# Six dense matmuls between the token embedding and the q projection of a two-layer vision tower

## The chip, the cores and the metric

The kernel runs as one program on the eight cores of one Trainium2 chip. The cores form two dies of four and exchange nothing: each has its own four images, and the weights are the same for all. The metric is the device time of the slowest core in microseconds. Each core has a matrix engine (TensorE, PE in the profile; its weight loads are PEld), a vector engine (VectorE, DVE), a scalar engine (ScalarE, ACT), GpSimd (POOL) and a queue engine (SyncE, SP) that starts every transfer here.

## The reference

Of 32 images of 96x96 pixels in three channels, each is cut into 36 patches of 768 values. A matrix maps a patch to a token of 256 values; a class token is put in front and a position embedding is added, so an image has 37 tokens. Two layers follow, in float32:

```python
h = tok(x, W, b, cls_token, pos_embedding)          # (32, 37, 256)
h = layernorm(h + attn0(h))                         # 16 heads of 16, causal
h = layernorm(h + moe(h))                           # 8 experts, top 2, capacity
h = layernorm(h + attn1(h))                         # 16 heads of 64, causal
h = layernorm(h + bitlinear_ffn(h))                 # ternary weights, 8-bit activations
```

What matters here is the very first stretch: `tokens = patches @ W.T + b`, and then `q = h @ q_heads.T`, `k = h @ k_heads.T`, `v = h @ v_heads.T` and the scores of the first attention.

## The kernel before, in words

A core works on four images as two pairs (`PAIRS = 2`). Every engine has an order of work written out by hand, one list of calls per engine, and the engines meet at semaphores. PSUM is used as eight banks of 128x512 float32; the table `FILLINGS` (lines 65 to 77) says which bank each product fills and in which order, and `claim` (line 299) makes TensorE wait until the bank's last content has been read.

TensorE's list begins at line 639. It waits for a block of ones, runs `warm_up` (line 381, 72 small bf16 matmuls into bank 7) and then `embed` (line 388). The patches and the embedding matrix come in four transfers (`CHUNKS`, line 46), and the matmuls of a chunk wait for its transfer. The products of the two halves of the token width stand in banks 0 and 1. VectorE reads them in `keep_h0t` (line 909), adds the position embedding and writes `h0t`; before that it has to wait for the constants, whose transfer SP starts behind the four chunks (line 333), and to prepare them (lines 1166 to 1172). TensorE meanwhile stands at the wait of line 403 in `project0`. Behind it in TensorE's order are q0 and k0 (16 matmul records, as a float32 product shows as two), values0 (8), the masks (4), the scores of q against k (64 small ones, `psum<-k_of,q`), four more masks, the turned scores (64, `psum<-q_of,k`), then two rounds of `max_flip` and `less_max`, and `mix0`, the first product with the values (`psum<-v,pt`). VectorE's `row_max` and `keep_nmax` and ScalarE's copies and exponentials stand between these.

`keep_warm` (line 376) is a helper that exists already: it runs n bf16 matmuls of a 128x128 block of ones against 512 columns of ones, into a bank whose content nobody reads. It stands at four places of the second layer's last part (lines 732 to 741). Bank 7, to which `warm_up` writes, is claimed for real work first by the scores of the first attention (`("s0", 1, 6, 7)`, line 66).

The weights of later stages stream in all through this stretch, started by SP without waits up to line 342; line 345 waits for the token products.

Of the kernel before, what the change touches and what calls it, by code (L numbers as in the profile page):

```python
# [41 lines left out]
WARM_UP = 72  # L42
WARM_COLUMNS = 64
WARM_NOPS = 60

CHUNKS = (2, 2, 1, 1)
CHUNK_AT = tuple(sum(CHUNKS[:i]) for i in range(len(CHUNKS) + 1))
# [35 lines left out]
def vit_tower(nc, consts, xw, qk0w, v0w, o0w, we, qk1w, v1w, o1w, wg, wu, wd, out):  # L83
    ctx = ExitStack()
    with ctx:
# [137 lines left out]
        banks = [psum[:, i, :] for i in range(8)]  # L223
# [75 lines left out]
        def claim(pe, kind, n=0):  # L299

            want = FILLINGS[len(claimed)]
            assert want[0:2] == (kind, n), f"{kind} {n} out of order"
            claimed.append((kind, n))
            for held in dict.fromkeys(h for i in want[2:] for h in holders[i]):
                pe.wait_ge(*drained_when(*held))
            for i in want[2:]:
                holders[i] = [(kind, n)]
            return bank_of(kind, n)
# [8 lines left out]
        def packed(x):  # L317
            return x.rearrange("p (i s) -> p i s", s=SLOT)[:, :, 0:S]
# [41 lines left out]
        def _(pe):  # L360
            def mm(o, l, r, first=True, last=True):
                return nc.tensor.matmul(o, l, r, start=first, stop=last)  # L362
# [13 lines left out]
            def keep_warm(n, bank):  # L376

                for _ in range(n):
                    mm(bank[:, :].rearrange("p (r n) -> p r n", r=4), ones_b[:, :], ones_b[:, :].unsqueeze(1).to_broadcast([128, 4, 128]))

            def warm_up():

                for _ in range(WARM_UP):
                    mm(banks[7][0:32, 0:WARM_COLUMNS], few_ones[:, :], ones_b[:, 0:WARM_COLUMNS])
                for _ in range(WARM_NOPS):
                    pe.nop(nofuse=True)

            def embed():

                ps = [claim(pe, "tok", m) for m in range(KD)]  # L390
                for i in range(len(CHUNKS)):
                    pe.wait_ge(w_in[f"xw{i}"], 16)
                    for m in range(KD):
                        for k in range(CHUNK_AT[i], CHUNK_AT[i + 1]):
                            last = mm(ps[m][:, 0:T], tokw_t[:, k, m * 128:(m + 1) * 128], x_in[:, k, :], k == 0, k == KP - 1)
                            if k == KP - 1:
                                last.then_inc(full["tok"], 1)

            def project0(kind, at):
                ps = claim(pe, kind)  # L400
                pe.wait_ge(w_in[kind], 16)
                for k in range(KD):
                    pe.wait_ge(drained["tok"], k + 1)
                    for m in range(KD):

                        c = at + m * 128
                        last = mm(ps[:, m * T:(m + 1) * T].rearrange("p (i s) -> p i s", s=S), qk0w_t[:, k, c:c + 128],
                                  packed(h0t[:, k, :]), k == 0 and m == 0, k == KD - 1 and m == KD - 1)
                last.then_inc(full[kind], 1)
# [229 lines left out]
            pe.wait_ge(ones_b_ready, 2)  # L639
            warm_up()  # L640
            embed()
            project0("q0", 0)
            project0("k0", D)
            values0(0)
# [802 lines left out]
```

## Time and profile before

| | |
|---|---|
| median of 3 runs | 128.44 us (127.87 to 130.06) |
| the profiled execution's own time | 128.2 us |
| its span on the slowest core (core 5) | 126.3 us |
| spans of the other seven cores | 120.6 to 122.3 us |
| PE busy on core 5 | 97.9 us (77%) |
| DVE, ACT, POOL busy on core 5 | 64.7, 44.2, 31.7 us |
| mean granted TensorE clock, by core | 0.853 to 0.892 |

The span runs from the first to the last instruction of a core; the time of an execution holds about 1.9 us besides. A granted clock of 1.00 is the upper of TensorE's two levels (2.4 GHz), 0.50 the lower (1.2 GHz). "issue" is time in which an engine waited for nothing that the profile shows. The profile traces all eight cores of one execution, so one and the same stretch can be read eight times, with transfers that land at different times.

### The profile page before, as it was taken

What the parts mean: (1) busy time and instruction counts of PE and PEld (TensorE: products, weight loads), DVE (VectorE), ACT (ScalarE), POOL (GpSimd) and SP (SyncE); (2) the same over time, 40 slices, a digit from 0 to 9 for tenths busy, and PEclk for the clock granted to TensorE, in tenths of its full rate; (3) what the DMA queues carried; (4) which work ended last, traced back from release to release, by engine and by line L of the source; (5) the groups of instructions that cost most, each with busy time, mean ns of one, the idle gap of its engine ahead of it and who ended that gap; (6) DMA issues with size and microseconds to landing.
All of it is one profiled execution on the core that took longest, in us unless ns stands there. A gap on an engine that the chain in (4) does not pass through costs nothing.

```text
span 126.3 us, 2774 instructions; the slowest of 8 cores (120.6 to 126.3 us)
## 1 busy us (share of the span) xinstructions
PE 97.9 (77%) x1134; PEld 74.9 (59%) x1134; DVE 64.7 (51%) x167; ACT 44.2 (35%) x76; POOL 31.7 (25%) x51
## 2 busy tenths in 40 slices
PE   6863992779998498724999597999999796699730
PEld 6752971239995174503777496887667795344520
DVE  0004340221121579999858770273346436879981
ACT  4000440042015201369339886157411201278200
POOL 6000033000002499644120300003900002730031
PEclk9999998555555558997699959999999999999995
DMA  4989999970000027399500000000000000000002
GB/s 125 204 210 372 285 283 359 340 283 8 0 0 0 0 36 296 130 272 389 213 0 0 0 0 3 5 5 0 5 0 0 5 0 0 0 5 5 0 0 83
DMA packets 3693, 12.38 MB, mean 98 GB/s; under 512 B 352, under 2 KB 1504, under 8 KB 3040
## 3 DMA queue, kind: packets, MB, share of 16 engines
q1 hardware_dynamic: 3680, 12.20, 29.8%
q8 instruction: 9, 0.15, 0.4%
q14 instruction: 4, 0.03, 0.1%
HBM read 11.94 MB, written 0.26 MB: 97 GB/s over the span
## 4 chain that ended last, share of the span: by engine, by line
PE 56%; DVE 18%; issue 9%; DMA 7%; ACT 5%; POOL 2%; SPq 1%; POOLq 1%; DVEq 0%
PE psum L362 51%; DMA cst<-in_consts 7%; DVE gap L996 4%; PE psum L372 3%; DVE chosen L1009 2%; SPq L332 1%; DVE nmax_t L933 1%; DVE hmax L1099 1%; DVE we_lo L983 1%; ACT space_vo L824 1%; PE psum L465 1%; ACT we_hi L750 1%; DVE h L964 1%; ACT space_xw L750 1%; POOL rstd L1300 1%
## 5 line engine op out<-in xcount | busy, mean ns | idle before, releaser
L1306 POOL TENSOR_TENSOR we_lo<-space_we,we_hi 128x1024 fp32r<-128x1024 f32 x4 | 9.3, 2358 | 15.2 <-ACT we_hi L750 15.2
L1298 POOL TENSOR_SCALAR var_eps<-mv 101x1 f32<-101x1 f32 x8 | 1.7, 218 | 44.9 <-DVE mv L959 40.8
L362 PE MATMUL psum<-h2t,space_qk 128*128 128x148 f32 x64 | 10.6, 328 | 0.5 <-ACT h2t L750 0.5
L362 PEld LDWEIGHTS psum<-h2t,space_qk 128*128 128x128 f32 x64 | 9.9, 220 | 1.2 <-issue 0.7
L362 PE MATMUL psum<-space_xw 64*37 64x37 f32 (+1 forms) x280 | 7.3, 208 | 2.7 <-DMA space_xw<-in_xw 1.8
L362 PEld LDWEIGHTS psum<-space_xw 64*37 64x37 f32 (+1 forms) x280 | 5.9, 118 | 4.5 <-DMA space_xw<-in_xw 2.5
L944 DVE RECIPROCAL rsum<-psum 101x4 f32<-101x4 f32 (+1 forms) x10 | 1.9, 194 | 12.8 <-PE psum L362 12.7
L1306 POOL TENSOR_TENSOR o1w_lo<-space_vo,o1w_hi 128x1024 fp32r<-128x1024 f32 x2 | 4.7, 2373 | 14.7 <-ACT o1w_hi L750 14.7
L362 PE MATMUL psum<-we_hi,h1t_hi 128*101 128x512 f32 x16 | 7.9, 491 | 0.0
L362 PEld LDWEIGHTS psum<-v,pt 37*64 37x64 f32 x128 | 7.0, 222 | 1.2 <-issue 1.2
L933 DVE TENSOR_TENSOR nmax_t<-psum,cst 64x592 f32<-64x592 f32 x4 | 3.1, 766 | 8.9 <-PE psum L465 8.9
L362 PE MATMUL psum<-we_lo,h1t_hi 128*101 128x512 f32 x16 | 7.4, 462 | 0.0
L362 PE MATMUL psum<-we_hi,h1t_lo 128*101 128x512 f32 x16 | 7.2, 453 | 0.0
L362 PE MATMUL psum<-v,pt 37*64 37x17 f32 x128 | 7.2, 266 | 0.0
L926 DVE TENSOR_REDUCE nmax<-psum 101x16 f32<-101x592 f32 x4 | 3.0, 772 | 7.5 <-PE psum L362 7.5
L362 PE MATMUL psum<-o1w_hi,we_hi 128*101 128x256 f32 x16 | 4.7, 296 | 2.1 <-DVE we_lo L983 2.1
L768 ACT ACTIVATE pt<-psum 101x592 f32<-101x592 f32 x4 | 2.7, 679 | 9.6 <-PE psum L362 9.5
L750 ACT ACTIVATE space_xw<-psum 128x296 f32<-128x296 f32 x8 | 3.3, 416 | 6.3 <-PE psum L362 6.3
L1168 DVE TENSOR_SCALAR cst<-cst 128x36 f32<-128x36 f32 x2 | 0.5, 238 | 9.9 <-DMA cst<-in_consts 9.9
L1306 POOL TENSOR_TENSOR v1w_lo<-space_vo,v1w_hi 128x1024 fp32r<-128x1024 f32 x2 | 4.7, 2372 | 3.1 <-ACT v1w_hi L750 3.1
L750 ACT ACTIVATE we_hi<-psum 128x404 fp32r<-128x404 f32 x4 | 1.9, 506 | 9.6 <-PE psum L372 9.6
L362 PEld LDWEIGHTS psum<-space_w,pt 37*64 37x64 f32 x128 | 4.1, 134 | 1.8 <-issue 1.6
(173 smaller groups left out, 236.5 us busy)
## 6 DMA issues: line engine op xcount, KB each, us to landing
space_we<-in_we SPq DMA_DIRECT2D x4, 512.0 KB, 11.0
space_qk<-in_qk1w SPq DMA_DIRECT2D x2, 1024.0 KB, 13.9
space_vo<-in_v1w SPq DMA_DIRECT2D x1, 1024.0 KB, 14.9
space_xw<-in_wg SPq DMA_DIRECT2D x1, 1024.0 KB, 16.1
space_we<-in_wu SPq DMA_DIRECT2D x1, 1024.0 KB, 5.0
space_we<-in_wd SPq DMA_DIRECT2D x1, 1024.0 KB, 7.3
space_vo<-in_o1w SPq DMA_DIRECT2D x1, 1024.0 KB, 11.4
space_xw<-in_xw SPq DMA_DIRECT2D x2, 404.0 KB, 4.4
```

The source lines that it names most:

```text
L332: sp.dma_start(xw_t[:, c, :], xw[:, c, :]).then_inc(w_in[f"xw{i}"], 16)
L362: return nc.tensor.matmul(o, l, r, start=first, stop=last)
L372: last = nc.tensor.transpose(ps[0:size, i * step:i * step + GT], src[:, i * size:(i + 1) * size], (ident if id_ is None else id_)[0:GT, 0:GT])
L750: return nc.scalar.activation(o, i, ACT.Copy, scale=scale)
L768: nc.scalar.activation(pt[:, 2 * b:2 * b + 2, :, 0:S], half_banks(f"st{layer}", b), ACT.Exp).then_inc(drained[f"st{layer}"], 1)
L926: nc.vector.tensor_reduce(nmax[b][:, 0:64].rearrange("p (z x) -> p z x", z=2)[:, :, 0:4 * PAIRS], half_banks(f"s{layer}", b), AX.X, ALU.ma ...
L933: nc.vector.tensor_tensor(nmax_t[b][:, :, :, :], x.unsqueeze(2).to_broadcast([64, IMG, 4 * PAIRS, S]), pick_f[0:64].unsqueeze(1).unsqueeze ...
L944: nc.vector.reciprocal(rs, ps[:, :, width]).then_inc(rsum_ready[layer], 1)
L996: nc.vector.tensor_tensor(gap[g][:, :], top[g][:, 1:2], top[g][:, 0:1], ALU.subtract).then_inc(gap_ready, 1)
L1009: nc.vector.tensor_tensor(chosen[g][:, :], first[g][:, :], second[g][:, :], ALU.add).then_inc(chosen_ready, 1)
L1298: nc.gpsimd.tensor_scalar(var_eps[g][:, i:i + 1], mv[g][:, i, 1:2], EPS, None, ALU.add).then_inc(ln_shift[i], 1)
L1306: nc.gpsimd.tensor_tensor(parts[1][:, c], raw[:, c], parts[0][:, c].bitcast(F32), ALU.subtract).then_inc(lo_ready, 1)
```

## The change

A constant `WARM_Q = 6` and one call: behind `embed()` and ahead of `project0("q0", 0)`, `keep_warm(6, banks[7])`.

```diff
 WARM_NOPS = 60
+WARM_Q = 6
...
             warm_up()
             embed()
+            keep_warm(WARM_Q, banks[7])
             project0("q0", 0)
             project0("k0", D)
```

Six matmuls of 128x128 against 512 columns in bf16, each with its weight load, are put into TensorE's list; they wait for nothing and nobody waits for them. Every later instruction of TensorE moves back by twelve places in its program.

## Rows read from the trace of the kernel before

**Rows 1.** Spans and mean granted TensorE clock of four of the eight cores

```profile
core 0: 120.8 us, clock 0.878
core 1: 120.8 us, clock 0.879
...
core 5: 126.3 us, clock 0.853
core 6: 122.3 us, clock 0.876
```

**Rows 2.** Chain of waits on core 5, 9 to 28 us: start, us, what

```profile
2.58 8.41 DMA cst<-in_consts
...
12.01 0.23 DVE h0t L913
...
19.12 2.38 issue
```

**Rows 3.** Timeline, core 5, TensorE: start us, us, engine, line, operation, [idle before <-releaser]

```profile
9.71 0.77 PE L362 MATMUL psum<-space_xw 128*128 128x148 f32 x4 [0.54 <-DMA space_xw<-in_xw]
12.37 2.25 PE L362 MATMUL psum<-h0t,space_w 128*128 128x148 f32 x16 [1.89 <-DVE h0t L913]
14.46 1.89 PE L362 MATMUL psum<-space_w,h0t 128*101 128x256 f32 x8
...
18.48 0.64 PE L362 MATMUL psum<-q_of,k 32*37 32x74 f32 x25
21.50 1.24 PE L362 MATMUL psum<-q_of,k 32*37 32x74 f32 x39 [2.38 <-issue]
...
27.55 3.60 PE L362 MATMUL psum<-v,pt 37*64 37x17 f32 x64
```

**Rows 4.** Timeline, core 5, TensorE, the helper's dense matmuls near the end

```profile
110.70 0.59 PE L362 MATMUL psum<-ones_b 128*128 128x512 bf16 x2
...
113.78 1.89 PE L362 MATMUL psum<-ones_b 128*128 128x512 bf16 x8
```

**Rows 5.** Timeline, core 1, TensorE, 3 to 40 us

```profile
12.33 3.55 PE L362 MATMUL psum<-h0t,space_w 128*128 128x148 f32 x16 [1.51 <-DVE h0t L913]
15.68 2.31 PE L362 MATMUL psum<-space_w,h0t 128*101 128x256 f32 x8
...
20.11 1.08 PE L362 MATMUL psum<-q_of,k 32*37 32x74 f32 x64
21.13 0.31 PE L465 MATMUL psum<-cst,nmax 101*128 101x101 f32 x1
...
25.24 3.60 PE L362 MATMUL psum<-v,pt 37*64 37x17 f32 x64
```

**Rows 6.** Windows, core 0: start:end, length, busy us (records) of PE, PEld, DVE, ACT, POOL, granted clock, DMA share, GB/s

```profile
12.50:15.50 3.00, 3.00 (x15) 3.00 (x15) 0.00 (x0) 1.21 (x3) 0.00 (x0) 0.54 0.97 309
```

**Rows 7.** Windows, core 5, the same columns

```profile
21.00:24.50 3.50, 2.14 (x48) 1.38 (x48) 0.77 (x1) 0.00 (x0) 0.00 (x0) 0.50 0.96 348
58.50:62.00 3.50, 3.50 (x9) 2.47 (x10) 3.43 (x13) 2.56 (x6) 0.00 (x0) 0.51 0.89 359
```

**Rows 8.** Page, core 5: busy time of PE and PEld with instruction counts; granted clock in 40 slices

```profile
PE 97.9 (77%) x1134; PEld 74.9 (59%) x1134; DVE 64.7 (51%) x167; ACT 44.2 (35%) x76; POOL 31.7 (25%) x51
...
PEclk9999998555555558997699959999999999999995
```

**Rows 9.** Page, core 5, the instruction queue: packets, MB, share of 16 engines

```profile
q8 instruction: 9, 0.15, 0.4%
```

**Rows 10.** Transfers, core 5, 19 to 20 us: the same queue

```profile
q8 instruction: 1, 0.02, 6.0%
```

**Rows 11.** Transfers, core 1, 16 to 17 us: the same queue

```profile
q8 instruction: 1, 0.02, 5.9%
```

**Rows 12.** Timeline, core 7, TensorE, the q and k projections

```profile
12.22 3.92 PE L362 MATMUL psum<-h0t,space_w 128*128 128x148 f32 x16 [1.12 <-DVE h0t L913]
```

**Rows 13.** Timeline, core 6, TensorE, the first product with the values

```profile
23.62 3.48 PE L362 MATMUL psum<-v,pt 37*64 37x17 f32 x64
```

## The prediction

> **What bounds the kernel now.** I read the spans of the cores first, because the metric is the slowest core: one core stands alone at 126.3 us, four at 120.6 to 120.8 (two of them shown), core 6 at 122.3 [rows 1]. So an edit counts only as far as it reaches a core like core 5. Second, the chain of waits of core 5 around the change: the constants land, VectorE prepares them and writes h0t, TensorE starts q at 12.37, and at 19.12 comes 2.38 us of "issue" [rows 2]. Third, TensorE's timeline: it idles 1.89 us ahead of q, where the six matmuls go, and then again 2.38 us in the middle of one group of equal matmuls, after 25 of the 64 turned scores [rows 3]. Nothing changes in the program at that place, so no semaphore holds it; I read it as a wait for code. One packet of the instruction queue runs on core 5 between 19 and 20 us [rows 10], and TensorE goes on at 21.50. On core 1 that packet runs between 16 and 17 [rows 11], and there the 64 run without a break [rows 5].
>
> Fourth, the granted clock. On core 0 it is 0.54 from 12.5 to 15.5 [rows 6], so mostly the lower level, behind the idle time ahead of q; core 1 shows the same in its durations: q and k take 3.55 us against 2.25 on core 5, the values 2.31 against 1.89 [rows 3, 5]. That is 1.30 + 0.42 = 1.72 us which four cores pay (0, 1, 4 and 7) and cores 2, 3, 5 and 6 do not. Core 5 is at the upper level there and falls only at 21, behind the wait for code: 0.50 from 21.0 to 24.5 [rows 7], and slices 8 to 15 of the page stay there [rows 8].
>
> **The change part by part.**
>
> *The six matmuls themselves.* Two of the helper's take 0.59 us and eight 1.89 [rows 4], so one more costs (1.89 - 0.59) / 6 = 0.217, and six take 0.59 + 4 x 0.217 = 1.46 us at the upper level. The cover on core 5 is VectorE's work on constants and tokens: embedding ends at 9.71 + 0.77 = 10.48, q starts at 12.37, 1.89 us later [rows 3]. 10.48 + 1.46 = 11.94, so 0.43 is left and the cost is 0. Where the idle time is 1.12 us [rows 12], they could end 0.34 late. If the lower level ruled while they run, they would take at most twice 1.46 = 2.92, 1.03 late on core 5. If such a delay came, the wait for code is behind it: q moved back by less than 2.38 only shortens that wait. I take 0 on core 5; ends: 0 and +0.34 where there is no such wait.
>
> *What is queued behind them.* The wait of line 403 and everything after it on TensorE, by program order; no DMA, no semaphore, no other engine. The signal of the token products stands ahead of the six, so SP's wait of line 345, and with it the gate weights and qk1, is passed at the same time. Bank 7 is free until the masks. Nothing else: 0.
>
> *The clock in the projections.* On cores that fall there, 1.72 us go away if the six keep the level up. Bounds: 0 if they do not, 1.72 if they do. I take 1.72, for core 5 and the others with the level kept had TensorE busy in the same stretch. On core 5 itself it is 0: it was at the upper level already.
>
> The Trainium skill (TensorE: Matmul & The Clock Gate, "Why this matters for your kernels") advises to leave no long idle gaps between bursts of matmuls; by that rule alone each core that fell gains the whole 1.72. The rows agree on where the level fell, and say nothing of what such a core meets next.
>
> *What is late next.* The cores that gain reach the turned scores 1.72 earlier, core 1 at 20.11 - 1.72 = 18.39, and meet the wait for code that they had missed. On core 5 TensorE resumed 1.5 to 2.5 us after the packet started (19 to 20, then 21.50); for core 1 the same gives 17.5 to 19.5 for a packet at 16 to 17. I take 19.1 (a delay of 2.4 from 16.7). Then 45 matmuls remain at (21.13 - 20.11) / 64 = 16 ns, 0.72 us, and the flip comes at 19.8 instead of 21.13: 1.3 of the 1.72 stay. On a core whose code lands like core 5's nothing would stay. This cuts the gain of the faster cores to between 0 and 1.3.
>
> The Trainium skill (Runtime: NRT & Kernel Launch, "Instruction fetch mechanics") says that the code is streamed while the engine executes, and that crossing into the next block is mostly hidden. Here a row shows 2.38 us that are not hidden, so I go by the row; by the page the four cores would keep all of 1.72.
>
> *Twelve places in the program.* The page counts 9 packets of code and 2268 matmuls and loads [rows 8, 9], about 252 instructions a packet. From the stop back to the end of the embedding are 25 + 4 + 64 + 4 + 8 + 16 = 121 matmuls, 242 instructions without the waits. If the code is asked for one packet ahead, the request falls among the last few matmuls of the embedding, ahead of the six, and does not move. But the first instruction that needs it moves by twelve: TensorE stops after 19 turned scores, not 25, and 45 follow the wait, not 39. On core 5 six more at 1.24 / 39 = 32 ns are +0.19 us, on the chain. Ends: 0 and +0.19 if the request stays; if it stood behind the wait of line 403, the six would pull it ahead by up to 1.89, and the wait would shrink to 0.49.
>
> *Sum for core 5.* 126.3 + 0 + 0 + 0.19 = 126.5; the profiled execution took 128.2, of which 1.9 lie outside the span, so 128.4. The median of the runs shown is 128.44, 0.24 above that execution: 128.6 us.
>
> **After this stretch.** From the first product with the values to the end, core 5 takes 126.3 - 27.55 = 98.8 us, core 6 122.3 - 23.62 = 98.7, core 1 120.8 - 25.24 = 95.6 [rows 1, 3, 5, 13]. That difference of 3.2 is not work: on core 5 the clock falls again, to 0.51 at 58.5 to 62.0 [rows 7], and once more in slice 24 [rows 8]. So the place of the falls later on decides more than this gap, and a small shift of the work against them can add or remove 3.2 us. A shift of 0.19 on core 5 is small; one of 1.3 on core 1 is not, and can eat what it gained.
>
> **The rivals.**
>
> *The gain lands (14%).* In other executions the slowest core may be one that falls in the projections. Then it loses 1.72 less whatever of it the code takes: 128.4 - 1.7 = 126.7 us. For: four of eight cores fall. Against: those four are the four fastest.
>
> *The request for code is pulled ahead (8%).* If it stands behind line 403, core 5 gains 1.89 - 0.19 = 1.7: 126.7 again. The count above speaks against it by a handful of instructions only.
>
> *The late falls go (8%).* The slowest cores move so that their rest takes 95.6 in place of 98.8: 128.6 - 3.2 = 125.4 us. For: four cores show it. Against: the work of core 5 moves by 0.19 only.
>
> *Slower (9%): the wait for code costs the clock.* Cores kept at the upper level now stop at the turned scores, as core 5 does, and the level falls there: core 6, which stayed up, reached the product with the values at 23.62, core 5 at 27.55, and 6.05 after resuming. A core that joins with a late packet and the 3.2 us of later falls on top of core 5's own time ends at 128.6 + 3.2 = 131.8. It decides when the slowest core meets one pair of falls more than now; cores 0 and 1 show that they have room of 5.5 us before they count, so it has to be a core like 5.
>
> *It does not do what it says (8%).* The level falls in spite of the six; the time is that of before, 128.4 to 128.6.
>
> **How the numbers follow.** My forecast, 128.6 us, has 53%. A measurement of this kernel tells 2% from no change: under 125.9 or over 131.0. The cases at 126.7 and the one without effect lie within it. Faster: the 8% of the late falls and 1% of the rest. Slower: 9%. Same: 82%. The range takes in 126.7 less 0.1 and, above, the runs shown (to 130.06) plus 0.2: 126.6 to 130.2; the cases at 125.4 and 131.8 are left out, 17%.
>
> **What would show it.** Right: cores with 2.3 us for q and k on all eight; an issue wait after 19 turned scores on most, also on those that ran through before; the slowest core still one with a late packet and falls in the expert stage. Wrong: q starting later than 0.2 after h0t; the packet moved ahead by a microsecond or more; the slowest core's q and k shrinking from 3.6 to 2.3; or a slowest core that rests 95.6 us behind its product with the values.

## The result and the profile after

The changed kernel took **124.05 us** (median of 4 runs, 123.08 to 124.12) beside 128.37 us of the kernel before (4 runs on the same chip, 127.87 to 130.06): a ratio of 0.967, with a 95% interval of 0.964 to 0.971. It is faster by 4.3 us. The prediction of 128.6 us (126.6 to 130.2) was wrong, and its range missed. Some executions of every kernel here run some per cent longer with the cores of a die at a lower granted clock: the medians are over all executions, the ratios and the times called undisturbed leave those out, and no ratio is given where few remain.

The profiled execution of after took 124.01 us. Its spans and granted clocks by core, four of the eight, answer to [rows 1]:

```profile
core 0: 122.2 us, clock 0.863
core 1: 117.5 us, clock 0.905
...
core 3: 120.7 us, clock 0.874
...
core 5: 117.2 us, clock 0.904
```

All eight cores are shorter than the slowest of before, and core 5, which stood alone at 126.3, is now the shortest. The slowest, core 0, is read against it. First its page: the granted clock in 40 slices, and the instruction queue.

```profile
PEclk9999998555555579995999679999999999999995
...
q8 instruction: 9, 0.15, 0.5%
```

The number of packets of code is as before, and the shape of the clock nearly so: a long stretch at the lower level from slice 8 (to 14, before to 15), then short falls in slices 19 and 23 to 24 (before 19 to 20 and 24) [rows 8]. What differs is read around the start of the long stretch, on the timeline of TensorE on core 0 (start, us, operation, idle before):

```profile
9.58 0.77 PE L363 MATMUL psum<-space_xw 128*128 128x148 f32 x4 [0.49 <-DMA space_xw<-in_xw]
10.19 1.46 PE L363 MATMUL psum<-ones_b 128*128 128x512 bf16 x6
11.79 2.28 PE L363 MATMUL psum<-h0t,space_w 128*128 128x148 f32 x16
...
17.93 1.08 PE L363 MATMUL psum<-q_of,k 32*37 32x74 f32 x64
18.94 0.31 PE L466 MATMUL psum<-cst,nmax 101*128 101x101 f32 x1
20.11 0.94 PE L363 MATMUL psum<-nmax_t,ones 32*37 32x296 f32 x8 [0.86 <-DVE nmax_t L935]
...
23.41 3.60 PE L363 MATMUL psum<-v,pt 37*64 37x17 f32 x64
```

The six stand between the embedding and q and take 1.46 us. The 64 turned scores are one group, without the "issue" in their middle [rows 3]. What goes with it stands in the transfers of that core between 12 and 13 us: the packet of code that core 5 of before got between 19 and 20 [rows 10] has come already.

```profile
q8 instruction: 1, 0.02, 6.1%
```

It is so on all eight cores: this packet starts at 10.6 to 12.5 us, where it started at 16.7 to 19.2 before, and no core pauses. The slowest core's span, before (core 5) against after (core 0), splits like this:

| stretch | before | after | gain |
|---|---|---|---|
| to the start of q | 12.37 | 11.79 | 0.58 |
| q to the turned scores | 6.11 | 6.14 | 0.0 |
| turned scores to the first product with values | 9.07 | 5.48 | 3.59 |
| from there to the end | 98.75 | 98.8 | 0.0 |

The 0.58 is when the constants and the weights of q land, which differs from execution to execution: q starts at 11.3 to 11.8 us on the eight cores here, but at 11.7 to 12.1 on seven cores of a second profile of the same kernel, told below with its eighth (and between 11.3 and 13.2 over all other cores of this study). The 3.59 are the pause, 2.38, and 1.21 of slower matmuls behind it. The granted clock shows these on core 0, in the same windows as [rows 6, 7] (columns as there):

```profile
12.50:15.50 3.00, 3.00 (x21) 2.66 (x20) 1.33 (x3) 1.60 (x4) 0.00 (x0) 1.00 0.98 311
21.00:24.50 3.50, 2.64 (x34) 1.46 (x31) 0.77 (x1) 1.63 (x3) 0.00 (x0) 0.50 1.03 304
```

In the projections core 0 is at 1.00 where it was at 0.54: the six kept the clock. From 21 on it is at the lower level, like core 5 of before, but by then it has the turned scores behind it and is at its second flip. The same place on core 1:

```profile
11.75 2.26 PE L363 MATMUL psum<-h0t,space_w 128*128 128x148 f32 x16
...
17.88 1.08 PE L363 MATMUL psum<-q_of,k 32*37 32x74 f32 x64
...
22.49 2.91 PE L363 MATMUL psum<-v,pt 37*64 37x17 f32 x64
```

q and k take 2.26 us here, against 3.55 in [rows 5], and the first product with the values starts 2.75 us earlier. So the change did two things: it kept the clock, as forecast, and it brought a packet of code forward by 5 to 8 us, which was not forecast. The experiments ask which of them made the time, and how the second came about.

### The profile page after: what moved, and what is told of

Its sections match the earlier page's. It is cut to its first block, busy times and chain, and to the rows that moved or that the text cites. A ratio compares the mean times of both kernels' runs of the same rounds, so it can differ in the third digit from the quotient of the medians.

```text
span 122.2 us, 2786 instructions; the slowest of 8 cores (117.2 to 122.2 us)
## 1 busy us (share of the span) xinstructions
PE 99.1 (81%) x1140; PEld 76.0 (62%) x1140; DVE 64.7 (53%) x167; ACT 44.3 (36%) x76; POOL 31.7 (26%) x51
## 4 chain that ended last, share of the span: by engine, by line
PE 56%; DVE 18%; DMA 7%; issue 7%; ACT 5%; POOL 2%; SPq 2%; POOLq 1%; DVEq 0%
PE psum L363 52%; DMA space_w<-in_qk0w 7%; DVE gap L998 4%; PE psum L373 3%; DVE chosen L1011 2%; SPq L333 1%; DVE nmax_t L935 1%; DVE hmax L1101 1%; DVE we_lo L985 1%; ACT space_vo L826 1%; ACT we_hi L752 1%; DVE h L966 1%; PE psum L466 1%; ACT space_xw L752 1%; POOL rstd L1302 1%
## 5 line engine op out<-in xcount | busy, mean ns | idle before, releaser
L363 PE MATMUL psum<-h2t,space_qk 128*128 128x148 f32 x64 | 10.6, 329 | 0.5 <-ACT h2t L752 0.5
L363 PE MATMUL psum<-space_xw 64*37 64x37 f32 (+1 forms) x280 | 7.9, 212 | 1.6 <-ACT space_xw L752 0.9
L363 PEld LDWEIGHTS psum<-space_xw 64*37 64x37 f32 (+1 forms) x280 | 6.7, 122 | 3.1 <-ACT space_xw L752 1.5
L363 PE MATMUL psum<-ones_b 128*128 128x512 bf16 x22 | 5.7, 379 | 0.0
```

## The experiments

In all of them "the packet" is the first packet of the instruction queue q8 in the span (a second one often follows between 18 and 24 us), "early" is a start up to 14.1 us and "late" one from 15.8 on; "the pause" is the issue wait inside the turned scores. Every profile gives both for eight cores, so even one execution has eight observations, though they share whatever is peculiar to it.

**The kernel before once more.** No edit.

> The kernel before, unchanged, for a second profile. Both theories: a code packet at 16 to 19 us on every core, a pause of 0.5 to 2.4 us after 25 turned scores on the cores that kept the upper clock, none or little on those that fell in the projections; slowest core 124 to 127 us. Open: whether q starts at 11.8 to 12.7 us again (then the 11.3 to 11.8 of the changed kernel belongs to the change) or at 11.3 to 11.8 (then it differs from one execution to the next).

It took 130.96 us beside 129.96 (median of 7). Two of its cores, on TensorE's timeline, first core 2 and in the second fence core 4:

```profile
20.32 0.64 PE L362 MATMUL psum<-q_of,k 32*37 32x74 f32 x25
24.11 1.25 PE L362 MATMUL psum<-q_of,k 32*37 32x74 f32 x39 [3.15 <-issue]
```

```profile
18.23 1.08 PE L362 MATMUL psum<-q_of,k 32*37 32x74 f32 x64
```

The pause is again after exactly 25 of 64, and it goes with the packet: the three cores whose packet came after 20 us pause for 2.97 to 3.54 us, the four at 16.7 to 18.2 for 0.3 or not at all. On core 4 the packet came at 11.31, the only early one of the eight; the other seven lie at 16.69 to 21.72. So the kernel before can have its code early too, and rarely does. Cores 2 and 6 had fallen in the projections and paused for 3.15 and 2.97 us all the same, which the expectation had ruled out.

**Filler ahead of the embedding instead of behind it.** Twelve instructions more, none in the idle gap.

```diff
-WARM_UP = 72
+WARM_UP = 78
```

> Only the code is shifted: 78 warm-up matmuls in place of 72 (twelve instructions more, ahead of the embedding), nothing in the gap. Theory C (the request for the next piece of code stands behind TensorE's wait for the tokens; twelve instructions more put it ahead of that wait): packet at 10 to 13 us on all cores, no pause in the turned scores, ratio 0.965 to 0.975 (124 to 125 us), though some cores still run the projections at the lower clock (3.6 us for q and k). Theory K (the kept clock is the gain): packet at 16 to 19, pause after 19 turned scores, ratio 1.00.

126.59 us, median of 4; the undisturbed ones were 126.29 and 126.03, where the kernel before on the same chip had 128.42, 128.57, 129.28 and 129.96 (mean 129.06). All eight packets are early, at 9.58 to 10.79, and there is no pause. Core 5:

```profile
12.65 4.31 PE L362 MATMUL psum<-h0t,space_w 128*128 128x148 f32 x16 [1.43 <-DMA space_w<-in_qk0w]
...
21.73 1.08 PE L362 MATMUL psum<-q_of,k 32*37 32x74 f32 x64
```

Nothing stands in the gap, and the clock falls in the projections, on seven of eight cores: q and k take 4.31 us on core 5. With the code in time and the clock lost, 129.06 becomes 126.16: about 2.9 us for the code alone, from four executions and two.

**The six in the gap, every later instruction at its old place.** What the six add, `warm_up` gives back.

```diff
-WARM_UP = 72
+WARM_UP = 66
+WARM_Q = 6
...
+            keep_warm(WARM_Q, banks[7])
```

> Only the work in the gap is changed: six dense matmuls there, 66 warm-up matmuls in place of 72, so every instruction from the q projection on has its old place in the program. Theory C: packet back at 16 to 19 us, pause after 25 turned scores on all cores, ratio 0.99 to 1.01. Theory K: ratio 0.965 to 0.975, q and k in 2.3 us on all cores. Both: no core falls in the projections.

124.74 us, median of 8; ratio 0.962 (0.954 to 0.971); undisturbed mean 124.53. The packets are early on all eight cores (11.9 to 14.0), without a pause, though q and everything behind it have the numbers that they had before. The expectation had the packet back at 16 to 19 here. So it is not the number of an instruction alone that decides when its code is fetched. Core 0's timeline:

```profile
12.09 2.18 PE L363 MATMUL psum<-h0t,space_w 128*128 128x148 f32 x16
...
18.12 1.08 PE L363 MATMUL psum<-q_of,k 32*37 32x74 f32 x64
```

Against the run with the filler ahead, which also had its code in time, the kept clock brings 126.16 - 124.53 = 1.6 us (two executions and five), near the 1.72 that the prediction read from [rows 3, 5].

**Two in place of six.** `WARM_Q = 2`, 0.59 us in the gap.

> Two dense matmuls in the gap in place of six: four instructions, 0.6 us. Theory C: if the request stands within the first four instructions behind the wait, packet at 10 to 13 us and ratio 0.965 to 0.975; if further behind, packet at 16 to 19, pause after 23 turned scores, ratio 1.00. Theory K: too little work to keep the clock on the cores that fall, ratio 0.99 to 1.00.

125.6 us, median of 4, undisturbed 124.58 and 124.45. All eight packets are early (11.2 to 11.9), no pause, no core fell in the projections. Two do what six do.

**The changed kernel again, and with the boundary pushed behind the wait.** The second takes twenty-four instructions out of `warm_up`, so that the boundary, the place where the next piece of code would be asked for, moves by as much: by the prediction's count from the last matmuls of the embedding to behind the wait for the tokens.

```diff
-WARM_UP = 72
+WARM_UP = 60
+WARM_Q = 6
...
+            keep_warm(WARM_Q, banks[7])
```

> The changed kernel itself, to stand beside the next ones on one chip. Theories C and K together (code request and kept clock both count, and the median falls by the sum): ratio 0.955 to 0.972, packet at 10.5 to 12.5 us, no pause, q and k in 2.3 us on all cores.

> Six dense matmuls in the gap and twelve warm-up matmuls fewer (60): what stands at the piece's boundary is now twelve instructions further back, inside the q projection, behind the wait for the tokens. Theory C: the request cannot come before the wait ends, so the packet is at 16 to 21 us again, TensorE pauses after 31 turned scores, and only the kept clock is left: ratio 0.985 to 1.00. Theory K: ratio 0.955 to 0.972 all the same.

The changed kernel: 125.36 us, median of 6, undisturbed 123.73 and 124.96, packets at 11.4 to 12.6. On its core 5 the last chunk of patches was late, and TensorE idled ahead of the six:

```profile
10.86 1.36 PE L363 MATMUL psum<-space_xw 128*128 128x148 f32 x4 [1.73 <-DMA space_xw<-in_xw]
12.00 2.56 PE L363 MATMUL psum<-ones_b 128*128 128x512 bf16 x6
14.40 1.80 PE L363 MATMUL psum<-h0t,space_w 128*128 128x148 f32 x13
```

At the lower level the six took 2.56 us. The tokens stood ready at 12.84, and q started only at 14.40: up to 1.56 us lost, on the core that was the slowest of that execution. That is the cost which the prediction bounded at 1.03 for core 5 of before; it is not always 0.

With 60: 129.6 us, median of 5, undisturbed 127.98 and 129.17, where the kernel before on the same chip had 128.66 as its only undisturbed one. All eight packets are late (17.43 to 20.23) and all eight cores pause, for 1.03 to 3.69 us. Core 0:

```profile
10.03 1.46 PE L363 MATMUL psum<-ones_b 128*128 128x512 bf16 x6
11.52 2.28 PE L363 MATMUL psum<-h0t,space_w 128*128 128x148 f32 x16
...
17.66 0.71 PE L363 MATMUL psum<-q_of,k 32*37 32x74 f32 x31
19.91 1.22 PE L363 MATMUL psum<-q_of,k 32*37 32x74 f32 x33 [1.54 <-issue]
...
25.93 3.60 PE L363 MATMUL psum<-v,pt 37*64 37x17 f32 x64
```

This is the test that decides. The six are there and keep the clock (q and k 2.2 to 2.3 us on all eight cores), q starts no later than before (11.5 to 12.6 us), and yet the time is about that of the kernel before, because TensorE arrives at the turned scores early and stands there until its code comes. The pause sits six matmuls further on, 31 in place of 25, exactly as the twelve instructions fewer say.

**Two instructions ahead.** `WARM_UP = 73`.

> One small warm-up matmul more than before, two instructions, no work in the gap. Theory C: if the boundary is at the first instruction behind the embedding, two instructions are enough: packet at 10 to 12 us on all cores, no pause, 126 to 127 us (ratio 0.97 to 0.98) as with 78. If it is further behind: packet at 16 to 21, ratio 1.00. Theory K: ratio 1.00.

129.38 us, median of 5, undisturbed 126.50. Two packets of eight are early (11.83, 12.21), six late (16.28 to 23.26). Core 6:

```profile
17.64 0.59 PE L362 MATMUL psum<-q_of,k 32*37 32x74 f32 x24
22.61 1.25 PE L362 MATMUL psum<-q_of,k 32*37 32x74 f32 x40 [4.37 <-issue]
```

The pause is now after 24, one matmul earlier, and may last 4.37 us. One more small matmul in `warm_up` is no remedy.

**Is it the other transfers?** A packet of code moves through the same engines as the weights. The gate weights and qk1, 2 MB, are held until q is done:

```diff
-            sp.wait_ge(full["tok"], KD)
+            sp.wait_ge(full["q0"], 1)
```

> The kernel before with one wait of SP changed: the loads of the gate weights and of qk1 (2 MB) start behind the q projection (about 13.5 us) and not behind the token products (10.4). Theory Q (the request is made at 10 to 12.5 us and its packet waits behind these 2 MB): packet at 11 to 14 us, no pause, 126 to 128 us. Theory L (the packet waits for other loads, or the request itself is late): packet at 15 us or later, pause after 25 turned scores, 128 to 131 us.

129.91 us, median of 6. One packet early (11.61), seven late (16.34 to 18.51), and five cores pause, for 0.51 to 1.64 us. It isn't these two megabytes alone. The next run holds v1w as well, and all three until the first scores are done:

```diff
-            sp.dma_start(v1w_raw, v1w).then_inc(w_in["v1"], 16)
...
-            sp.wait_ge(full["tok"], KD)
+            sp.wait_ge(full["s0"], 2)
+            sp.dma_start(v1w_raw, v1w).then_inc(w_in["v1"], 16)
```

> The kernel before, with the loads of v1w, the gate weights and qk1 (3 MB) moved behind the scores (about 21 us), so that only loads started before 9.2 us are under way. Theory L1 (the packet of code queues behind the weight loads): the loads under way end by about 15 us and the packet comes at 12.5 to 15; no pause, or below 0.5 us. Theory L2 (the request itself is made late): packet at 16 to 21 us whatever is loaded, pause after 25 turned scores as before.

129.9 us, median of 6, undisturbed 128.39; two packets early (11.64, 10.97), six at 17.02 to 18.88. The transfers that were left still filled the engines to 21 us, so this run did not make the quiet stretch that it was meant to make, and says nothing about it. The following one does: all weights behind those of q, k and v wait for the first scores (the stages behind then wait for their weights, so its total time can't be compared).

> The kernel before with all loads behind v0w (expert weights, o0w, v1w, gate weights, qk1) started behind the scores, so the transfer engines are free from about 11 us until then. The expert weights come late, so its total time tells nothing. Queue theory: packet at 12.4 to 14 us on all cores, no pause in the turned scores. Late-request theory: packet still at 15.5 to 18 us, within 1 us of being asked for.

Windows of core 5 (start:end, length, PE busy, granted clock, share of the transfer engines, GB/s), and in the second fence the packet of its instruction queue between 16 and 17 us:

```profile
12.00:13.00 1.00, 1.00 (x9) 1.00 0.01 2
13.00:14.00 1.00, 1.00 (x10) 1.00 0.00 0
14.00:15.00 1.00, 1.00 (x6) 1.00 0.00 0
15.00:16.00 1.00, 1.00 (x7) 1.00 0.00 0
16.00:17.00 1.00, 1.00 (x60) 1.00 0.07 16
```

```profile
q8 instruction: 1, 0.02, 7.0%
```

For four microseconds nothing is in the way of a packet, and none comes; it runs at 16.10. So on this core the load of the transfer engines is not what holds it, and the likely reading is that it is asked for late. But the load has a part too. Of the seven other packets six come at 10.41 to 14.03 and one at 15.82, so that six of eight are early where the kernel before and its kin with more load had 4 of 32, and only core 0 pauses, for 0.24 us. In the kernels with more load the late packets lie at 16.3 to 23.3, and the pauses reach 4.4 us. How much of a delay is a late request and how much is load, one execution can't say.

**Later gaps.** The changed kernel falls to the lower level again behind 21 us, and for a time between 56 and 62 and between 66 and 72. The helper was put into two waits of TensorE ahead of these stretches, first into one, then into both.

```diff
+            keep_warm(6, banks[2])       # ahead of h1_flip(0), second run only
...
+            keep_warm(12, banks[0])      # ahead of places(1)
```

> The changed kernel with twelve more dense matmuls (2.6 us at the upper clock) where TensorE waits 2.7 to 4.0 us for the second pair's choice of experts (places(1)). Theory P: on the slowest cores the clock falls in that wait and again near 68 us, and these falls make the rest from the product with the values to the end 98.7 us in place of 95.4; with the wait filled no core falls near 54 and 68 us, the spans draw together at 117 to 120 us, ratio to the kernel before 0.94 to 0.955. Rival: the falls move elsewhere or the filler delays the experts; ratio 0.965 to 0.98.

> As the one before, and six dense matmuls more while TensorE waits for the first pair's normalised tokens (h1_flip(0), 1.4 us idle). Theory P: the clock rises earlier, at 38 to 42 us, and the experts of the first pair run at the upper level; 0.5 to 1 us less than with the twelve alone. Rival: six take up to 2.6 us at the lower level, 1.2 us more than the idle time, and cost what they bring.

The first took 126.29 us, median of 4 (one undisturbed, 122.35), the second 125.58, median of 5 (undisturbed 124.32 and 124.69). On the same chip the kernel before had a median of 130.84 with nothing undisturbed, so there are no ratios. In the first, on core 3, twelve matmuls cover the gap:

```profile
48.67 2.76 PE L363 MATMUL psum<-ones_b 128*128 128x512 bf16 x12
51.66 0.18 PE L363 MATMUL psum<-chosen,before_b 101*101 101x8 bf16 x1 [0.23 <-DVE chosen L1012]
```

The windows of that core, 52 to 62 and 66 to 72 us (busy PE, granted clock, share, GB/s), first of this run and then of the changed kernel:

```profile
52.00:62.00 10.00, 9.24 (x46) 1.00 0.38 124
66.00:72.00 6.00, 5.32 (x158) 1.00 0.02 4
```

```profile
52.00:62.00 10.00, 9.05 (x39) 0.83 0.62 179
66.00:72.00 6.00, 5.91 (x33) 0.72 0.00 0
```

Yet the total hardly moves. In both traces four cores run slower behind these places. Core 3 of the second run, windows with the same columns as above:

```profile
75.00:115.00 40.00, 36.96 (x430) 0.81 0.01 2
```

The granted clock is 0.81 there, which is neither of the two levels, from about 70 to 120 us, on cores 2, 3, 6 and 7; in the first run it was cores 0, 1, 4 and 5. In the second run their spans are 121.7 to 122.5 us against 118.0 to 120.5 of the four others. This level can't be laid to the fillers: it stands over the same stretch in traces of kernels that have neither, as on core 6 of the run that holds the gate weights and qk1 until q is done:

```profile
75.00:115.00 40.00, 36.52 (x547) 0.81 0.01 2
```

So whether the two fillers are worth anything stays open; nothing beats the changed kernel beyond doubt. The same two with the later loads:

> The dense matmuls of all three places and the later loads together. If the later loads help beyond the code: below the kernel with both fillers by up to 0.5 us; if they only free a queue that nobody waits for: the same; if v1w or the gate weights now come late for their readers near 47 and 57 us: 1 to 3 us slower.

126.97 us, median of 5, all disturbed; packets at 10.82 to 11.88. No gain.

**What brings the request forward: number, place or time?** Three kernels with one profile each; the kernel before took 129.16 us in its one execution beside them. The first puts two *small* matmuls in the gap, as many instructions as two of the helper's but almost no time:

```diff
             embed()
+            for _ in range(2):
+                mm(banks[7][0:32, 0:WARM_COLUMNS], few_ones[:, :], ones_b[:, 0:WARM_COLUMNS])
```

> Two small matmuls (128x32 against 64 columns, 0.05 us each) in the gap: four instructions and no time. Place theory: packet at 10.5 to 12.5 us on all eight cores, no pause, though some cores fall in the projections. Time theory (the engine must be at work past the boundary for some 0.4 us before it meets the wait): packet at 16 to 22 us on most cores, pause after 23 turned scores.

```profile
10.55 0.23 PE L362 MATMUL psum<-ones_b,few_ones 128*32 128x64 bf16 x2
11.76 2.25 PE L362 MATMUL psum<-h0t,space_w 128*128 128x148 f32 x16 [0.98 <-DVE h0t L915]
...
17.87 1.08 PE L362 MATMUL psum<-q_of,k 32*37 32x74 f32 x64
```

126.51 us, median of 3. Core 0 above has 0.23 us of filler and 0.98 us of waiting behind it, and its code is early, as on all eight (10.85 to 12.61); cores 2 and 4 fell in the projections. The second has the same four instructions ahead of the embedding, `WARM_UP = 74`:

> Two more warm-up matmuls, four instructions ahead of the embedding. 73 gave two early packets of eight, 78 eight of eight. Place theory: five to eight of eight early, as the boundary is passed four instructions sooner. Time theory: as the embedding's last four matmuls take 0.125 us each, 0.25 us more ahead of the wait: three to six of eight.

```profile
12.09 2.25 PE L362 MATMUL psum<-h0t,space_w 128*128 128x148 f32 x16 [1.63 <-DVE h0t L913]
...
18.20 0.59 PE L362 MATMUL psum<-q_of,k 32*37 32x74 f32 x23
22.88 1.25 PE L362 MATMUL psum<-q_of,k 32*37 32x74 f32 x41 [4.09 <-issue]
```

127.67 us, median of 2. Two packets early (10.77, 11.26), fewer than either theory expected, six late (16.44 to 20.46), core 0 with a pause of 4.09. Behind the wait, this kernel and the one with two small matmuls have every instruction at the same number. The third keeps every later instruction at its old number, with two dense ones in the gap, `WARM_UP = 70` and `WARM_Q = 2`:

> Two dense matmuls in the gap, 70 warm-up matmuls: every instruction from the q projection on stands where it stood before the change. Place theory: packet at 16 to 21 us on most cores, pause after 25 turned scores. Time theory: packet at 11 to 14 us on most cores, no pause.

124.16 us, one run; all eight packets early (10.5 to 13.6), no pause.

One count ties the pauses together. Of TensorE's records in the traces (matmuls, weight loads and waits) exactly 444 stand ahead of the first matmul behind the pause, on all 39 cores that pause (for 0.2 us or more), whether `warm_up` has 72, 73, 74 or 60. So the pause belongs to a place in the program, whatever work stands there, and goes with a late packet each time.

All observations of the packet together:

| instructions added ahead of the embedding | in the gap | kernels | early |
|---|---|---|---|
| 0 | 0 | before, its repeat, the two with later loads | 4 of 32 |
| 2 | 0 | 73 | 2 of 8 |
| 4 | 0 | 74 | 2 of 8 |
| 12 | 0 | 78 | 8 of 8 |
| -4, 0 | 4 | two dense with 70; two small; two dense | 24 of 24 |
| -12, 0 | 12 | six with 66; six with 72 (five profiles) | 48 of 48 |
| -24 | 12 | six with 60 | 0 of 8 |
| 0 | 0 | before with all weights behind `v0w` held back | 6 of 8 |

## Why the prediction was wrong

**Right steps.** The price of the six was 0 on the path of after: 1.46 us as worked out, inside the idle time; the delay at the lower level, which the step bounded at 1.03, came once, with up to 1.56. What is queued behind them, bank 7 and SP brought no surprise. The clock stayed up in the projections (core 0 of after: 1.00 against 0.54), q and k take 2.3 us on the cores of after, and its size is 1.6 us against 1.72. The rest behind the first product with the values falls into the same two groups, about 95.3 and 98.8 us, and the slowest core still has the 98.8.

**The step that failed is "Twelve places in the program".** It counted where the request for the next piece of code stands, put it among the last matmuls of the embedding, and concluded that it is made there and doesn't move. The last matmuls of the embedding start at 9.71 [rows 3] and the packet ran at 19 to 20, and the prediction gave no reason for the nine microseconds between; that the six could shorten them was priced only for a request behind line 403. What the runs show in its place: where the embedding's last matmul is followed directly by the wait for the tokens, the packet mostly comes late, in 40 of 48 core traces (the first three lines of the table), and the one at 16.10 with idle transfer engines shows that it isn't the load alone. With four or more instructions between that matmul and the wait it comes early, in 72 of 72 core traces, unless the place of the request itself has moved behind the wait, as it would have with 60. That the engine's sequencer, once it stands in the wait, does not ask is a reading that fits this pattern; no trace shows the request or the sequencer's own state.

From that followed a wrong bound. If the request stood behind line 403, the text said, the six would bring it forward by at most their 1.89 us, and a pause of 0.49 would be left. That treats the gain as a shift in time. It was more like a change of order, with the packet 5 to 8 us earlier and the pause gone whole. The term was mis-sized twice: +0.19 in the sum against -2.38 measured, and the 1.21 of slower matmuls behind the pause was in neither the sum nor the price of the rival. The remaining 0.58 between the two slowest cores is the earlier start of q, which is luck of that execution. "The request for code is pulled ahead" was the nearest case; it had 8% and 126.7 us where 124.05 came.

The prediction's own signs say so: q and k took 2.3 us on all eight cores, as it asked of being right, but "the packet moved ahead by a microsecond or more", a sign of being wrong, came true on every core, and the "issue wait after 19 turned scores" on none.

**"What is late next" was right in kind.** The kept clock alone would have run into the wait for code: with `WARM_UP = 60` it does, on all eight cores, and the time is that of before. The clock's 1.6 us are worth something only where the code comes in time. The "slower" rival needed the late code and so did not come; neither did "the late falls go".

The Trainium skill (Runtime: NRT & Kernel Launch, "Instruction fetch mechanics") says that the sequencer fetches the next block while it executes the current one, and that the crossing is mostly hidden. The trace of after agrees, with no pause on eight cores; that of before doesn't, with 2.38 us on the slowest, and 4.37 with one matmul more. The forecast took the row with the pause and did not ask what hides the fetch elsewhere; that question belongs to the rival that had 8%. The same skill's rule on gaps (TensorE: Matmul & The Clock Gate, "Why this matters for your kernels") is borne out as far as the level goes: seven of eight cores fell with the filler ahead (q and k up to 4.31 us) and none with it in the gap, with 1.6 us between the two kernels. In the run with 60 the level is kept too, and the time does not follow.

**What stays open** is the exact condition. Four more instructions ahead of the embedding and four in the gap put the boundary at the same instruction behind the wait, and give 2 of 8 and 8 of 8. That speaks for the time or the place of the request against the wait, and against the number alone. Place alone doesn't explain why 12 more ahead help and 4 don't; time alone doesn't explain why the two small matmuls, 0.23 us, suffice. Nor does standing in the wait explain how late the late packets are: the wait is over when q starts, and they come 4 to 10 us behind that, 4.26 on the core with idle transfer engines (q at 11.84, packet at 16.10).

## What to carry to other kernels

An "issue" pause inside a group of equal matmuls, which moves by one matmul for each two instructions added ahead of it, is a wait for code; its packet in the instruction queue tells when the code was fetched, and a semaphore wait near the place where it would be asked for is the first suspect when it comes late. A few instructions that wait for nobody, put ahead of such a wait, can be worth more than the clock that they keep up, and taking a few out elsewhere can lose it again (72 against 60 in `warm_up` with the same six: 124.3 against 128.6 us, means of two undisturbed executions each, on one chip). When a filler is costed, ask both questions: what it keeps warm, and what it lets the sequencer ask for.

## What was not expected of the hardware

The code of a stretch that starts at 19 us was fetched at 16 to 23 us or at 10 to 13 and hardly ever between: over the 136 core traces of the table's first seven lines, the early ones end at 14.0 and the late ones begin at 16.3 (the run with the weights held back has one between, at 15.8). A granted clock of 0.81 stood over 40 us on two cores of each die while the two others of the die had 1.00 (cores 2, 3, 6 and 7 of the run with both later fillers, 75 to 115 us). The changed kernel's two traces have no such stretch, but kernels without those fillers do. What sets it was not tried.
